# Grouping O products and decay exponent products by matmul shape in a chunked delta-rule scan

### Which function is being tuned?

```python
def step(S, inp):
    qt, kt, vt, bt, gt = inp
    S = S * jnp.exp(gt)[..., None, None]
    v_new = (vt - jnp.einsum('bhk,bhkv->bhv', kt, S)) * bt[..., None]
    S = S + jnp.einsum('bhk,bhv->bhkv', kt, v_new)
    o = jnp.einsum('bhk,bhkv->bhv', qt, S)
    return (S, o)
_, oT = jax.lax.scan(step, S0, (qT, kT, vT, bT, gT))
...
o = o * jax.lax.rsqrt(jnp.mean(o * o, -1, keepdims=True) + NORM_EPS) * o_norm_w
o = o * jax.nn.silu(gate)
o = o.reshape(B, T, VAL) @ o_proj_w.T
```

### What does the change do?

The O products of a bank are put in two groups, first the four 64-row ones, then the four 128-row ones, with the accumulation flags set for the bank as a whole. The four ramps of the decays are issued first, each after the wait for its bank, and the 6-row products of the four banks follow.

```diff
             for i in range(4):
                 bank_free(T_, "E", a, i)
                 T_.matmul(bank("E", a, i), idb, ramp.unsqueeze(1).broadcast_to([128, 4, 128]), start=True, stop=False)
+            for i in range(4):
                 for q in range(4):
                     hh = 4 * i + q
                     mm = T_.matmul(bank("E", a, i)[:, hs(q, 128)], ga_t[ks, hs(hh, 128)], gb_t[ks, hs(hh, 128)],
...
                     for q in range(4):
-                        p, hh = (4 * i + q) % 8, 4 * i + q
+                        p = (4 * i + q) % 8
                         T_.matmul(bank("O", r, i)[:, hs(q, 128)], qg_t[r % 2][ps_, hs(p, 128)],
-                                  s_t[r % 2][ps_, hs(p, 128)], start=True, stop=False)
+                                  s_t[r % 2][ps_, hs(p, 128)], start=q == 0, stop=False)
+                    for q in range(4):
+                        hh = 4 * i + q
                         mm = T_.matmul(bank("O", r, i)[:, hs(q, 128)], bt_t[:, hs(hh, 128)], u_t[:, hs(hh, 128)],
-                                       start=False, stop=True)
+                                       start=False, stop=q == 3)
                     mm.then_inc(*pe.done("O", r, i))
```

### What does the profiler show before the change?

One profiled execution on the slowest core, in us unless ns is written; L12 is line 12 of the kernel. 1 busy time (PEld: TensorE's weight loads), 2 busy tenths in 40 slices (PEclk: granted clock), 3 DMA queues, 4 the chain that ended last, 5 costly groups with the idle time before them and its releaser, 6 DMA issues.

```text
span 2618.3 us, 58069 instructions; the slowest of 8 cores (2591.5 to 2618.3 us)
## 1 busy us (share of the span) xinstructions
PE 2195.9 (84%) x22280; PEld 1293.4 (49%) x22280; DVE 1435.9 (55%) x1893; ACT 1442.8 (55%) x1917; POOL 314.8 (12%) x199
## 2 busy tenths in 40 slices
PE   2699958788888888874789999993799999999997
PEld 2344425555555555663466666662344444444443
DVE  2488965455655655544555555542455555555552
ACT  5566757666666776755457777771333343333331
POOL 0000003112311311311111221211000000000000
PEclk9988977777777877765899999996899999999999
DMA  7931125564554345366556666676111212212011
GB/s 181 196 110 65 71 80 107 136 169 111 137 157 131 111 131 158 103 167 218 184 185 226 215 215 209 206 225 245 33 57 50 72 41 57 65 41 73 25 41 41
DMA packets 223402, 330.26 MB, mean 126 GB/s; under 512 B 146976, under 2 KB 160672, under 8 KB 215200
## 3 DMA queue, kind: packets, MB, share of 16 engines
q1 hardware_dynamic: 202736, 212.18, 27.1%
q0 software_dynamic: 13488, 64.04, 10.2%
q10 hardware_dynamic: 6912, 50.33, 5.8%
HBM read 260.17 MB, written 84.21 MB: 132 GB/s over the span
## 4 chain that ended last, share of the span: by engine, by line
PE 56%; DVE 18%; issue 11%; ACT 7%; DMA 5%; POOL 1%; SPq 0%; DVEq 0%; ACTq 0%; POOLq 0%
PE banks L2015 9%; PE banks L2002 8%; PE banks L347 7%; PE banks L1396 5%; PE banks L756 4%; PE banks L733 4%; DVE cv_sb L478 3%; PE banks L1446 2%; PE banks L1474 2%; DMA xt_sb<-xtok 2%; PE banks L849 2%; PE banks L847 2%; PE banks L742 1%; PE banks L745 1%; POOL es_sb L682 1%
## 5 line engine op out<-in xcount | busy, mean ns | idle before, releaser
L2002 PE MATMUL banks<-gw_sb,xqT_sb 128*128 128x512 fp8e4 x1024 | 243.5, 381 | 19.5 <-ACT g_sb L2081 18.4
L478 DVE SCALAR_TENSOR_TENSOR cv_sb<-pre_sb,convs_sb,cv_sb 128x2048 f32<-128x2048 f32 x96 | 225.7, 2351 | 33.4 <-ACT cv_sb L380 25.2
L2002 PE MATMUL banks<-wgu_sb,xqT_sb 128*128 128x512 fp8e4 x1024 | 241.9, 379 | 0.0
L2015 PE MATMUL banks<-wqv_sb,hT_sb 128*128 128x512 fp8e4 x1024 | 227.8, 381 | 7.3 <-DMA hT_sb<-h_sb 7.3
L2170 DVE SCALAR_TENSOR_TENSOR h_sb<-banks,xs_sb,g_sb 128x512 bf16<-128x512 f32 x128 | 94.6, 749 | 191.6 <-ACT g_sb L2081 87.7
L2081 ACT ACTIVATE g_sb<-banks,xs_sb 128x512 bf16<-128x512 f32 x128 | 84.7, 686 | 181.6 <-PE banks L2002 139.8
L682 POOL TENSOR_TENSOR es_sb<-e_sb,c_strict_sb 128x2048 f32<-128x2048 f32 x16 | 72.4, 4523 | 843.6 <-ACT e_sb L943 843.6
L2002 PEld LDWEIGHTS banks<-gw_sb,xqT_sb 128*128 128x128 bf16 x1024 | 98.0, 98 | 139.8 <-issue 30.5
L2015 PEld LDWEIGHTS banks<-wqv_sb,hT_sb 128*128 128x128 bf16 x1024 | 100.0, 98 | 126.5 <-issue 10.2
L2002 PEld LDWEIGHTS banks<-wgu_sb,xqT_sb 128*128 128x128 bf16 x1024 | 100.2, 98 | 120.9 <-issue 0.2
L756 PE MATMUL banks<-gw_sb,xnb_sb 128*128 128x512 bf16 x512 | 145.8, 436 | 12.2 <-DVE vb_sb L1083 10.3
(11 more groups left out here) (286 smaller groups left out, 4420.4 us busy)
## 6 DMA issues: line engine op xcount, KB each, us to landing
wf_sb<-wg ACTq DMA_DIRECT2D x16, 1024.0 KB, 7.6
wf_sb<-wu ACTq DMA_DIRECT2D x16, 1024.0 KB, 6.3
wf_sb<-wd ACTq DMA_DIRECT2D x16, 1024.0 KB, 6.1
wr_sb<-wg SPq DMA_DIRECT2D x32, 512.0 KB, 5.2
wr_sb<-wu SPq DMA_DIRECT2D x32, 512.0 KB, 4.9
wr_sb<-wd SPq DMA_DIRECT2D x32, 512.0 KB, 5.1
xt_sb<-xtok SPq DMA_DIRECT2D x16, 512.0 KB, 6.0
s_v<-post_sb SPq DMA_DIRECT2D x16, 512.0 KB, 3.3
```

The costliest lines, as they stand in the source:

```text
L478: V.scalar_tensor_tensor(cv, pre[:, i:i + T], convs_t[:, jj * 4 + i:jj * 4 + i + 1], cv, OP.mult, OP.add).then_inc(*ve.done("cv", jj))
L2002: mm = T_.matmul(pb[bank], xqT_t[c % 2][:, k * 128:(k + 1) * 128], t[:, o:o + 512], start=(k == 0), stop=(k == NCH - 1))
L2015: mm = T_.matmul(pb[4 + half], hT_t[:, k * 128:(k + 1) * 128], td_t[:, o:o + 512], start=(k == 0), stop=(k == 31))
```

### How fast was the old version?

| | |
|---|---|
| time, median of 3 runs | 2604.04 us (2597.28 to 2612.37) |
| profiled execution | 2619.79 us, span 2618.3 us on its slowest core |
| TensorE (PE) busy | 2195.9 us, 84% of the span |
| ScalarE (ACT) busy | 1442.8 us, 55% |
| VectorE (DVE) busy | 1435.9 us, 55% |
| O products, line 847 and line 849 | 256 matmuls each, 247 and 252 ns mean |
| E products, line 742 and line 745 | 64 and 256 matmuls, 605 and 302 ns mean |
| share of the chain that ended last | PE 56%, DVE 18%, ACT 7%; lines 849 and 847 2% each |
| 800 to 900 us of the span | PE busy 85.75 us, ACT 69.32, DVE 55.81; granted clock 0.77 |

### What was expected?

TensorE was taken to pace a chunk of the scan, with the chain of waits through it at both changed places. 2604 - 48 (O products) - 7 (faster step) = 2549 us, decay exponents adding nothing; range 2515 to 2580 us.

### Faster or slower?

The kernel needs nearly the same time, 0.36% less.

The kernel takes 2592.69 us (median), the kernel before 2601.48 us in the same rounds: ratio 0.9964, 95% interval 0.9948 to 0.9981, some 9 us of the 55 us that were forecast. Some runs were disturbed by a lower clock on one die or both: the ratios here are of the other runs alone and the medians of all, so a ratio can differ from the quotient of the medians beside it.

The account below looks back on a forecast made before the run.

Parts of the forecast that it names:

- 48 us from the O products: O products in the scan: fewer shape changes save about 3 us a chunk, 48 us over 16 chunks.
- 7 us from a better clock behind them: After the O products: a denser run might keep the faster step longer and quicken what follows, 7 us.
- for the decay exponents a gain of 0 to 3 us: Decay exponents: six of eight shape changes go, but the first bank completes over 1 us later; 0 to 3 us in all.
- exponentials 1.3 us later in 16 chunks for 21 us: Slower case: ScalarE's copies turn the 48 us into waits, exponentials start later, 21 us, giving 2625 us; slower had chance 0.02.

### Why was the prediction wrong?

It forecast 2549 us: 48 us from the O products, 7 us from a better clock behind them, and for the decay exponents a gain of 0 to 3 us, which entered the sum as nothing. The time was 2592.69 us.

**Main cause: the regrouped decay exponents take back more than half of what the O products bring.** The prediction saw that the first E bank would be complete more than 1 us later, and still counted a small gain, because ScalarE's exponentials end that stretch anyway. That step failed: the term was not 0 to 3 us gained but 26 us lost. With the O products alone regrouped the kernel took 2566.7 us against 2601.24 us, 35 us faster, and 26 us less than with both. With the decay exponents alone regrouped it took 2619.13 us, 18 us slower. ScalarE does end the stretch, but it begins with the first bank. Its table load of 1.28 us waits for that bank, and behind it come the exponentials, the squares of the keys and the factor with which VectorE normalises the keys. TensorE's level 1 waits for that last step, not for the keys but for the PSUM bank that VectorE reads there and that level 1 fills next. The table load moved from 1.41 to 2.51 us after the first ramp, and E to level 1 grew from 11.3 to 11.8 us a turn, though TensorE got through E itself 0.67 us sooner. Finishing the first bank ahead of the other ramps, with all else of the change kept, brought the table load back to 1.41 us and the whole turn from 49.05 to 47.06 us; that kernel's ratio to the kernel before is 0.9828 (0.9779 to 0.9876), where the change has 0.9964. The prediction did name this course, exponentials 1.3 us later in 16 chunks for 21 us, but only as part of a slower kernel in which the whole O gain is lost too; the 18 us came without that.

**The wait cost more than its length.** The clock was counted only as a gain. TensorE's wait ahead of level 1 grew from 1.2 to 2.2 us a turn, and behind it the granted clock fell, in 74 of 104 full turns, where with the kernel before it stayed at 1.00, TensorE's full 2.4 GHz, in all of them. In one such turn it was 0.83 and 0.59, and the second gate group took 3.08 us for 1.83. In the mean level 1 and that group took 0.9 us more a turn, nearly as much as the wait itself. The Trainium skill, "TensorE: Matmul & The Clock Gate", section "HAM oscillation — how this bites in real kernels", says that waits between bursts of matmuls can put the array back to the low clock, whose price then falls on the next burst; the trace agrees, with the 3.08 us group behind 2.90 us of standing still. The length of the wait does not decide it in a single turn: the turns whose clock fell had waits of 2.14 us in the mean, the others 2.44 us. What does decide it was not tried.

**The O products: right in mechanism and size, and then partly returned.** A change of matmul shape was put at 0.10 us, and a chunk's O products at 2.6 us for 6.05. They take 2.77 us, against 5.56 before, as means of all full turns; 2.79 x 16 = 45 us for 48. The Trainium skill, "TensorEngine Tiling (Array Packing)", Key Properties, says that TensorE drains when the tiling mode changes; the trace fits that, with a step of 0.16 us between alternating shapes and 0.05 to 0.06 us between equal ones, but does not show what fills the difference. The better clock came too: the granted clock of KU was 0.94 for 0.53 and that of level 5 was 0.89 for 0.50, as means of all full turns, and KU, level 5 and QK took 0.8 us less work a turn, 13 us over 16 turns, for the 7 us assumed. But O alone brought 35 us and not 58, since TensorE then ran into time that no semaphore explains, 48 us a core in the scan where it was 30 (46 with the whole change). With most of the scan's loads cut, with the whole change, these gaps fell from 46 to 15 us, so most of them hang on the transfers. Nearly all are the fetch of TensorE's program: 134 of 143 gaps before and 181 of 195 after end 1.1 to 1.7 us behind the end of a packet of the instruction queue, against 7 to 8% of moments taken at random. The Trainium skill, "Runtime: NRT & Kernel Launch", Instruction fetch mechanics, says that an engine's program comes in blocks of 16 KiB through DMA and that crossing a block is mostly hidden; the profile's instruction queue agrees on the size, 3.06 MB in 187 packets are 16.4 KB each, and in these gaps the crossing is not hidden.

The fetch is not what keeps the whole change small, though. With the loads cut, and with them the gaps, the change was still worth only a ratio of 0.995. From KU to PT a turn then took 5.70 us for 6.30, no more, because TensorE waited 1 us a turn longer for VectorE's last step of level 5; and the 2 us a turn that the decay exponents cost between the first gate group and KS were still there. How much O alone would bring without the gaps was not tried.

**What stays open.** The two halves alone give 0.986 x 1.0069 = 0.993, the whole change 0.9964 (0.9948 to 0.9981). So grouping the decay exponents costs 8 us more on top of the grouped O products than alone. The gaps without a semaphore are of the size of that difference: with the decay exponents alone regrouped they fell from 30 to 22 us a core, and on top of the grouped O products only from 48 to 46. Another part may be the fourth gate group, which takes 2.74 us a turn in the whole change and 2.46 us with the O products alone or with the first bank early; what ties it to E was not tried.

### What carries over to other kernels?

Putting matmuls of one shape side by side paid where the grouping stayed inside a bank, as with the four heads of an O bank, since no bank was complete later for it. It lost where it went across banks that the next engine takes one by one, as with E: then finish the first bank as early as before, and group the rest. Look for what the first consumer does ahead of its first result; a table load that waits with it belongs to the delay. Where banks go round in a ring, follow the delay to the product that takes over a bank, even if it does not read the data. A wait on TensorE is priced with the clock of the work behind it, and a stretch that is shortened on one engine must be read with the next waits in line, here the fetch of its program and behind that VectorE.

### What was not expected of the hardware?

Gaps of up to several microseconds on TensorE with no semaphore behind them, 30 us a core in the scan of the kernel before and 46 us after, end 1.1 to 1.7 us behind a packet of the instruction queue and hang on the other transfers: with these cut they are 13 and 15 us. While the decay exponents ran, TensorE was busy all the time (4.30 of 4.30 us before, 3.64 of 3.64 us after) at a granted clock of 0.50, the lower of its two levels, 1.2 GHz. ScalarE's table load, which no line of the kernel asks for, began only when the bank of the activation behind it was complete, although nothing else kept ScalarE busy for 1.30 us before it.
